# GpSimd masks 75 instead of 48 of 128 attention blocks, chosen by a table, in a new order of stages

### What is the reference?

```python
x = x + tanh(g_xattn[0]) * fake_quant(layernorm(x)) @ fake_quant(ctx)
x = x + tanh(g_ffn[0]) * (layernorm(x) @ W_base.T + b_base + 0.5 * fourier_adapters(layernorm(x)))
# third block: 32 heads of 16, 8 key/value groups
query, key, value = layernorm(x) @ w_q.T, ctx @ w_k.T, ctx @ w_v.T
scores = einsum('bghnd,bgsd->bghns', query, key) / 4.0
scores = where(mask, scores, finfo.min)          # mask: 256 x 512
out = einsum('bghns,bgsd->bghnd', softmax(scores), value)
x = x + tanh(g_xattn[1]) * out @ w_out.T
# fourth block: ternary weights, activations rounded to 8 bits
gated = relu(bitlinear(xn, w_gate))**2 * bitlinear(xn, w_up)
x = x + tanh(g_ffn[1]) * bitlinear(gated, w_down)
```

### What does the change do?

`by_keep` is now a look-up in a table that names, for each of the 32 chunks, which of its four blocks GpSimd masks: 75 blocks in all, in chunks 0, 1 and 3 to 31. The other 53 keep the added matmul. The 0/1 array is made in two parts: blocks 0 and 2 in a buffer of their own (`keep_even`, made in the preparation), blocks 1 and 3 in `product` (made at step 22). `pv` of one block number waits for the exponentials of the last chunk of its four unless that block is GpSimd's, and for the last GpSimd block of that number among the four chunks. The stride of the values shrinks from 24 to 18 elements, while the width that `pv` reads stays 32. The order of nearly all stages around the attention is new: in the preparation, of loads too, and in the steps.

```diff
@@ -53,7 +53,7 @@
 FCH = ((0, 512), (512, 512), (1024, FF - 1024))
 NE, R0, R1 = 3, 32, 8
 RR = R0 + R1
-VW, VS = 32, 24
+VW, VS = 32, 18
 NCHUNK = NT * NG
@@ -74,90 +74,86 @@
 PREPARATION = [
-    ("load_wkv",), ("vones",), ("scalars",), ("load_x", 0), ("products",), ("xstats", 0), ("ln0", 0, 1),
-    ("ln0", 0, 2), ("load_x", 1), ("ln0", 0, 3), ("ln0", 0, 4), ("ln0", 0, 5), ("load_ctx", 0), ("warm", 0, 0, 42),
-    ("load_ctx", 2), ("warm", 0, 1, 60), ("warm", 0, 4, 10), ("load_ctx", 1), ("xstats", 1), ("cquant", 0),
...
+    ("load_wkv",), ("warm", 0, 0, 42), ("load_x", 0), ("warm", 0, 1, 60), ("scalars",), ("products",), ("xstats", 0),
+    ("load_adapters",), ("ln0", 0, 1), ("ln0", 0, 2), ("ln0", 0, 3), ("load_ctx", 1), ("load_ctx", 0), ("load_x", 2),
+    ("vones",), ("k", 1, 0), ("k", 1, 1), ("adapters",), ("load_ctx", 2), ("ln0", 0, 4), ("ln0", 0, 5), ("xstats", 1),
+    ("load_ctxT", 4), ("load_x", 1), ("cquant", 0), ("q1T", 0), ("csum", 0), ("load_ctx", 3), ("ln0q", 0),
+    ("xstats", 2), ("xstats", 3), ("load_ctxT", 5), ("ln0", 1, 1), ("r", 0), ("ln0", 1, 2), ("ln0", 1, 3),
+    ("load_ctxT", 0), ("ln0", 1, 4), ("load_x", 3), ("p", 0), ("ln1", 0, 0), ("ln1", 0, 1), ("vt",), ("ln0", 1, 5),
+    ("ln1", 0, 2), ("ln1", 0, 3), ("load_dft", 0), ("load_wT", 0), ("ln0q", 1), ("load_ctxT", 1), ("pick",),
+    ("ln0r", 1), ("k", 0, 0), ("load_dft", 1), ("warm", 0, 4, 10), ("k", 0, 1), ("we",), ("load_enc",),
+    ("load_bias",), ("q1T", 1), ("load_wT", 3), ("load_wT", 1), ("ln1", 0, 4), ("ln1", 0, 5), ("hT", 0, 1),
...
+    ("p", 1), ("ln0r", 2), ("keepT", 0), ("ln0", 3, 5), ("load_wT", 2), ("load_ctxT", 2), ("load_mask",),
+    ("y0", 0, 0), ("y0", 0, 1), ("fabs", 0, 0), ("y0up", 0), ("ln2", 0, 0), ("ln2", 0, 1), ("y0", 0, 2), ("y0", 0, 3),
+    ("load_gate",), ("load_ctxT", 3), ("ln2", 0, 2), ("ln2", 0, 3), ("k", 0, 3), ("ln2", 0, 4), ("fabs", 0, 1),
...
 FILL = {
...
-    30: [("p", 3), ("oT", 0)], 34: [("aT", 0, 0), ("fscale", 1)], 38: [("keepT",), ("fround", 1, 0)],
...
+    7: [("ksplit", 1), ("q", 1, 0), ("q", 1, 1), ("r", 3), ("fclamp", 0, 1), ("fclamp", 0, 2)],
+    9: [("fternary", 0, 3)], 10: [("fload", 1), ("vcopy", 1), ("q", 1, 2), ("q", 1, 3), ("p", 3)],
+    14: [("ln1", 2, 0)], 15: [("ln1", 2, 1)], 16: [("ln1", 2, 2)], 19: [("ln1", 2, 3)],
+    20: [("ln1", 2, 4), ("ln1", 2, 5)], 22: [("bias", 2), ("keepT", 1)], 23: [("hT", 2, 1), ("qsplit", 1)],
...
 }
 CLAMPED = (2,)
 S_BANKS, T_BANKS = 3, 2
-KEEP_FROM = 8
-KEEP_ST = (0, 2)
+KEPT = "2 2 - 0123 012 0123 03 2 123 13 013 3 0123 0 012 23 0123 023 013 23 0123 023 0 123 012 2 2 23 012 023 123 3".split()
 
 
 def by_keep(c, s):
-    return c >= KEEP_FROM and s in KEEP_ST
+    return str(s) in KEPT[c]
 
 
 def blocks(t):
@@ -310,7 +306,8 @@
         product = sb("product", [P, D], F32)
         hid_qTs = (sb("hid_qT", [P, FT, P], BF16)[:, :, :],
                    stage_w[:, FF + FT * P // 2:FF + FT * P].bitcast(BF16).rearrange("p (k n) -> p k n", k=FT))
-        keep = product[:, :].bitcast(I32).rearrange("p (a s q) -> p a s q", a=SQ // P, s=len(KEEP_ST))
+        keep_even = sb("keep_even", [P, D], I32)
+        keeps = [a.rearrange("p (a s q) -> p a s q", a=SQ // P, s=2) for a in (keep_even[:, :], product[:, :].bitcast(I32))]
         alive = sb("alive", [P, SQ // P], F32)
         qs = sb("qs", [P, D], F32)
         parts = sb("parts", [P, 3, D], BF16)
@@ -586,12 +583,12 @@
                 elif kind == "keep":
 
                     c, i = stage[1:]
-                    if KEEPS.index(stage) == 0:
-                        wait_drained(pool, ("keepT",))
+                    if stage == [k for k in KEEPS if k[2] % 2 == i % 2][0]:
+                        wait_drained(pool, ("keepT", i % 2))
                     wait_drained(pool, ("t", c, i))
                     p = pt[:, c % 4, i, :].bitcast(I32).rearrange("p (h q) -> p h q", h=HG)
                     nt = c // NG % (SQ // P)
-                    nc.gpsimd.tensor_tensor(p, p, keep[:, nt, KEEP_ST.index(i):KEEP_ST.index(i) + 1, :].broadcast_to([P, HG, P]),
+                    nc.gpsimd.tensor_tensor(p, p, keeps[i % 2][:, nt, i // 2:i // 2 + 1, :].broadcast_to([P, HG, P]),
                                             ALU.mult).then_inc(kept, 1)
                 elif kind == "maxsplit":
 
@@ -817,8 +814,8 @@
                     pe.wait_ge(consts_ready, 1)
                     o = free_bank(pe, stage)[:, 0:256].bitcast(BF16)
                     for n in range(SQ // P):
-                        for i, st in enumerate(KEEP_ST):
-                            k = len(KEEP_ST) * n + i
+                        for i, st in enumerate((t, t + 2)):
+                            k = 2 * n + i
                             last = tr(o[:, k * P:(k + 1) * P], maskb[:, n, st * P:(st + 1) * P], ident_b[:, 0, :])
                     last.then_inc(fill(stage), 1)
                 elif kind == "pv":
@@ -828,10 +825,10 @@
                         wait_drained(pe, ("v", b))
                         o = free_bank(pe, ("o", sc))
                     o = bank[USE[("o", sc)][0]]
-                    if by_keep(4 * sc + 3, s):
-                        pe.wait_ge(kept, KEEPS.index(("keep", 4 * sc + 3, s)) + 1)
-                    else:
+                    if not by_keep(4 * sc + 3, s):
                         wait_drained(pe, ("t", 4 * sc + 3, s))
+                    for c in [c for c in range(4 * sc, 4 * sc + 4) if by_keep(c, s)][-1:]:
+                        pe.wait_ge(kept, KEEPS.index(("keep", c, s)) + 1)
                     for gi in range(4):
                         v0 = ((b * ST + s) * NG + (sc % 2) * 4 + gi) * VS
                         i = mm(o[gi * VW:(gi + 1) * VW, :], vflat[:, v0:v0 + VW], pt[:, gi, s, :],
@@ -1243,8 +1240,9 @@
                 elif kind == "keepT":
 
                     o = wait_filled(dve, stage)[:, 0:256].bitcast(BF16)
-                    dve.wait_ge(first_added, 2 * (NT - 1))
-                    v.tensor_scalar(keep.rearrange("p a s q -> p (a s q)"), o, -1.0, 1.0, ALU.max, ALU.add).then_inc(drain(stage), 1)
+                    if t:
+                        dve.wait_ge(first_added, 2 * (NT - 1))
+                    v.tensor_scalar(keeps[t].rearrange("p a s q -> p (a s q)"), o, -1.0, 1.0, ALU.max, ALU.add).then_inc(drain(stage), 1)
                 elif kind == "s":
                     j = stage[1]
                     c, hh = j // 4, j % 4
```

More of the change, by code:

```diff
@@ L76 @@
 PREPARATION = [
-    ("load_wkv",), ("vones",), ("scalars",), ("load_x", 0), ("products",), ("xstats", 0), ("ln0", 0, 1),
-    ("ln0", 0, 2), ("load_x", 1), ("ln0", 0, 3), ("ln0", 0, 4), ("ln0", 0, 5), ("load_ctx", 0), ("warm", 0, 0, 42),
-    ("load_ctx", 2), ("warm", 0, 1, 60), ("warm", 0, 4, 10), ("load_ctx", 1), ("xstats", 1), ("cquant", 0),
-    ("ln0q", 0), ("xstats", 2), ("xstats", 3), ("ln0", 1, 1), ("load_ctxT", 5), ("load_ctxT", 4), ("adapters",),
[8 rows of a table removed]
-    ("k", 0, 3), ("load_wT", 0), ("fsum", 0), ("load_gate",), ("load_ctxT", 1), ("load_ctxT", 6), ("load_ctxT", 2),
@@ new lines @@
+    ("ln1", 0, 2), ("ln1", 0, 3), ("load_dft", 0), ("load_wT", 0), ("ln0q", 1), ("load_ctxT", 1), ("pick",),
[3 rows of a table added]
+    ("p", 1), ("ln0r", 2), ("keepT", 0), ("ln0", 3, 5), ("load_wT", 2), ("load_ctxT", 2), ("load_mask",),
+    ("y0", 0, 0), ("y0", 0, 1), ("fabs", 0, 0), ("y0up", 0), ("ln2", 0, 0), ("ln2", 0, 1), ("y0", 0, 2), ("y0", 0, 3),
+    ("load_gate",), ("load_ctxT", 3), ("ln2", 0, 2), ("ln2", 0, 3), ("k", 0, 3), ("ln2", 0, 4), ("fabs", 0, 1),
+    ("fabs", 0, 2), ("load_ctx", 4), ("fabs", 0, 3), ("load_ctxT", 7), ("v", 0, 0), ("fsum", 0), ("load_wq",),
[4 rows of a table added]
@@ L98 @@
+    ("fternary", 0, 0), ("fround", 0, 2), ("fround", 0, 3), ("q1T", 2), ("y0", 1, 0), ("y0", 1, 1), ("fclamp", 0, 0),
+    ("y0", 1, 2), ("y0", 1, 3), ("qpick", 0, 0), ("qpick", 0, 1), ("r", 2),
 ]
 FILL = {
[5 rows of a table removed]
[L106 to L109, removed]
@@ L110 @@
-    30: [("p", 3), ("oT", 0)], 34: [("aT", 0, 0), ("fscale", 1)], 38: [("keepT",), ("fround", 1, 0)],
-    39: [("fround", 1, 1)], 41: [("fternary", 1, 0), ("fround", 1, 2)], 43: [("ln2", 2, 5)],
[5 rows of a table removed]
-    57: [("hT", 3, 1)], 58: [("fternary", 1, 1), ("fternary", 1, 2), ("fload", 2), ("fternary", 1, 3), ("ln3", 0, 2)],
[11 rows of a table removed]
-    104: [("fround", 2, 0), ("fround", 2, 1), ("hidden", 0, 0)],
-    105: [("fround", 2, 2), ("fround", 2, 3), ("ln3", 1, 5), ("ln3", 1, 6), ("fclamp", 2, 1)],
-    107: [("fternary", 2, 0)], 108: [("hidden", 0, 1)], 110: [("y1", 2, 0)], 112: [("ffactors", 1)],
@@ L132 @@
-    114: [("gu", 0, 2, 0)], 116: [("oT", 5)], 118: [("aT", 2, 1), ("ffactors", 0)], 119: [("gu", 0, 2, 1)],
-    120: [("hidden", 0, 2), ("fq", 0, 0)], 121: [("fclamp", 2, 2), ("fclamp", 2, 3), ("fternary", 2, 1)],
[18 rows of a table removed]
[12 rows of a table added]
+    35: [("aT", 0, 0), ("fclamp", 0, 3)], 36: [("fclamp", 1, 0)], 37: [("fclamp", 1, 1)],
```

(6 more changed lines are left out.)

### What did one profiled run look like?

The page is one execution under the profiler, slowest core; times in us unless marked ns, Lnnn a source line. Parts: engine busy times, 40 slices in busy tenths (PEclk is TensorE's granted clock), DMA queues, the critical chain, the costliest instruction groups (busy, mean ns, idle before and its releaser), DMA issues.

```text
span 252.9 us, 4671 instructions
## 1 busy us (share of the span) xinstructions
PE 237.6 (94%) x1450; PEld 122.2 (48%) x1472; DVE 206.9 (82%) x592; ACT 187.4 (74%) x317; POOL 123.2 (49%) x177
## 2 busy tenths in 40 slices
PE   8686999999999999999999999999999999998984
PEld 8522449857543353565354375335335245443532
DVE  1788858588996696897989866989799878899995
ACT  2364696897898999685977988669789989445632
POOL 7004864634350037584786374548998786300000
PEclk9889799999999999999999999999999999999999
DMA  5999961674862930001891000900000000000004
GB/s 174 355 386 441 389 260 35 139 164 117 348 170 66 155 145 3 1 1 45 145 392 64 4 0 21 166 3 1 4 1 0 3 0 0 3 1 0 0 3 166
DMA packets 9154, 27.63 MB, mean 109 GB/s; under 512 B 1514, under 2 KB 4122, under 8 KB 7882
## 3 DMA queue, kind: packets, MB, share of 16 engines
q1 hardware_dynamic: 8698, 21.63, 29.3%
q0 software_dynamic: 288, 5.70, 5.9%
q10 hardware_dynamic: 144, 0.00, 0.0%
HBM read 23.87 MB, written 3.41 MB: 108 GB/s over the span
## 4 chain that ended last, share of the span: by engine, by line
PE 59%; DVE 14%; ACT 9%; issue 7%; POOL 4%; DMA 3%; SPq 2%; DVEq 0%; ACTq 0%; POOLq 0%
PE bank L837 10%; PE bank L809 9%; PE bank L786 8%; PE bank L812 4%; PE bank L718 4%; PE bank L860 4%; PE bank L728 4%; ACT big L1032 3%; DMA big<-in_ctx 3%; PE bank L878 3%; POOL big L594 3%; PE bank L676 2%; PE bank L897 2%; PE bank L795 2%; DVE junk L1259 1%
## 5 line engine op out<-in xcount | busy, mean ns | idle before, releaser
L1259 DVE CUSTOM_DVE_ANT_0 junk<-bank,maskb 128x512 bf16<-128x512 f32 x128 | 82.8, 686 | 12.9 <-PE bank L786 12.4
L1032 ACT ACTIVATE big<-bank 128x512 f32<-128x512 f32 x128 | 73.9, 596 | 17.2 <-PE bank L809 11.2
L594 POOL TENSOR_TENSOR big<-big,product 128x512 int32<-128x512 int32 x48 | 61.6, 1285 | 33.0 <-ACT big L1032 32.6
L809 PE MATMUL bank<-qst,kst 99*128 99x512 bf16 x128 | 48.8, 382 | 0.5
L786 PE MATMUL bank<-kst,qst 96*128 96x512 bf16 x128 | 48.3, 382 | 0.7 <-DVE mx L1259 0.4
L837 PE MATMUL bank<-big,vp 128*32 128x512 f32 x256 | 30.6, 598 | 1.0 <-POOL big L594 0.4
L604 POOL TENSOR_TENSOR mx<-mx 128x4 f32<-128x4 f32 x64 | 14.2, 223 | 23.5 <-DVE mx L1259 21.3
L812 PE MATMUL bank<-ident_b,maskb 128*128 128x512 bf16 x65 | 24.7, 380 | 0.0
L786 PEld LDWEIGHTS bank<-kst,qst 96*128 96x128 bf16 x128 | 12.7, 99 | 22.0 <-issue 10.8
L809 PEld LDWEIGHTS bank<-qst,kst 99*128 99x128 bf16 x128 | 12.4, 97 | 19.1 <-ACT big L1032 9.3
L638 POOL TENSOR_SCALAR stage_w<-stage_w,wscale 128x1376 f32<-128x1376 f32 (+1 forms) x12 | 18.4, 1542 | 5.3 <-DVE wscale L1381 5.3
(11 more groups left out here) (191 smaller groups left out, 412.5 us busy)
## 6 DMA issues: line engine op xcount, KB each, us to landing
stage_w<-in_w_down POOLq DMA_DIRECT2D x1, 2816.0 KB, 9.8
stage_w<-in_w_gate SPq DMA_DIRECT2D x1, 2752.0 KB, 15.2
stage_w<-in_w_up POOLq DMA_DIRECT2D x1, 2752.0 KB, 11.1
qst<-q_parts SPq DMA_DIRECT2D x18, 128.0 KB, 4.9
big<-in_ctxT SPq DMA_DIRECT2D x8, 256.0 KB, 15.3
q_parts<-parts SPq DMA_DIRECT2D x12, 128.0 KB
x<-in_x SPq DMA_DIRECT2D x4, 256.0 KB, 6.3
big<-in_ctx SPq DMA_DIRECT2D x4, 256.0 KB, 6.7
```

The source lines that it names most:

```text
L594: nc.gpsimd.tensor_tensor(p, p, keep[:, nt, KEEP_ST.index(i):KEEP_ST.index(i) + 1, :].broadcast_to([P, HG, P]), ALU.mult).then_inc(kept, 1)
L809: i = mm(o[:, :], kst[0:KM, b, g, s * P:(s + 1) * P], qst[0:KM, tile % 2, g * HG:(g + 1) * HG, :], start=True, stop=by_keep(c, s))
L1032: fn(pt[:, c % 4, s, :], o[:, :], ACT.Exp).then_inc(drain(stage), 1)
L1259: v.tensor_tensor_reduce(junk[:, j % 2, :], o[:, :], maskb[:, tb(c // NG)[1], :], 1.0, HIDE, ALU.add, ALU.max, mx_parts[:, c % 3, 0, hh:hh ...
```

### What were the times without the change?

| | before |
|---|---|
| median of three runs | 252.97 us |
| the profiled execution's own time | 254.72 us |
| its span in the profile | 252.9 us |
| PE busy | 237.6 us (94%) |
| DVE busy | 206.9 us (82%) |
| ACT busy | 187.4 us (74%) |
| POOL busy | 123.2 us (49%) |
| shares of the chain that ended last | PE 59%, DVE 14%, ACT 9%, issue 7%, POOL 4%, DMA 3% |

### What did the forecast say?

The prediction took PE to bound the attention: 253.0 us, minus 5.9 for mask matmuls, plus 2 for GpSimd waits, plus 1 for loads, minus 1 for the order, gave about 249.0 us, range 245.5 to 253.0.

### Faster or slower?

The kernel now needs 2.9% less time.

The kernel after takes 246.44 us (median of 4 runs, 245.8 to 246.78) against 253.31 us before (median of 4). The ratio is 0.9708, 95% interval 0.9669 to 0.9747. The forecast was 249.0 us, range 245.5 to 253.0.

The account below looks back on a forecast made before the run.

Parts of the forecast that it names:

- 27 mask matmuls at 0.22 us are 5.9 us, all on the path: PE in the attention: mask matmuls fall from 80 to 53, each holding PE about 0.22 us; 5.9 us less.
- GpSimd keeps up on average, and 2 us are given back for waits: GpSimd masking: 27 more blocks, 34.7 us, fit on average; crowded stretches ahead of pv make PE wait, 2 us added.
- The rest of the new order is even, perhaps a microsecond better: Stage order around the attention: fills gaps around ACT and DVE, not priced; even or 1 us less.
- Strongest way to slower: weight rounding queues between masking blocks, 258.5 us: At eight pv stages PE waits about 1.3 us each, plus 1 us load delay: 258.5 us; slower by over 1%: 0.13.
- The loads run up to 1 us later: First 25 us: adapters and x, about 0.3 MB, load ahead of the last context tiles; up to 1 us added.
- The narrower stride of the values changes no shape: Values read by pv: the narrower stride leaves shapes unchanged; no time was counted for it.

### Why was the prediction right, and where its reasons were not?

The likeliest time was 249.0 us, the measured one 246.44, inside the range of 245.5 to 253.0. The direction and the carrying step, fewer mask matmuls on PE, were right; the step that took the order of stages for a small term beside it was not.

**The main cause.** Two effects make the 6.9 us. First, with the new order but only 48 of the table's 75 blocks on GpSimd the kernel took 250.05 us, about 3.3 us under the 253.3 of before, with as much mask work on PE: order and choice of blocks fit each other. In the trace the stretch of the `t` stages fell from 150.4 to 147.0 us, and PE's idle time in it from 2.5 of 150 us to 0.7 of 147; the other half of the 3.4 us was not traced. Second, the other 27 blocks take mask matmuls off PE and bring 3.6 us more, from 250.05 to 246.44 (stretch of `t` from 147.0 to 142.8 us). The split is good to about a microsecond: the interval of the kernel with 48 blocks is 0.9798 to 0.9897 of before.

**27 mask matmuls at 0.22 us are 5.9 us, all on the path.** Right in kind. Measured were 3.6 us by the medians and 4.2 us in the trace; PE's idle time in the stretch rose from 0.7 to 2.0 us again, which is most of the difference to 5.9. With the 2 us that the prediction gave back, its 3.9 us for these blocks came close.

**GpSimd keeps up on average, and 2 us are given back for waits.** The size was a little too large: with GpSimd's 75 operations left out altogether the kernel took 245.2 us, 1.2 us less. But the reason, the average, was wrong. With 75 blocks spread evenly, in the same order, the kernel took 261.4 us, and with blocks 0 and 2 of the first eight chunks added to the old order, where GpSimd had most room on average, 261.1 us. Only the right places work.

**The rest of the new order is even, perhaps a microsecond better.** This step failed. The order is a condition of the gain: the new table in the old order took 269.3 us, and the old 48 blocks in the new order 259.9 us. Both parts of the change, each alone, make the kernel slower; only together are they faster. So there is no price of the order by itself: the 3.3 us above hold for the order together with a choice of blocks that fits it. That the forecast came out although this was left out is in part luck, since nothing in the profile before could show that the two were fitted.

**Strongest way to slower: weight rounding queues between masking blocks, 258.5 us.** This mechanism is real, and the change was spared it by placement. With the four roundings of the third weight moved back to where they stood before (steps 104 and 105, not 101, 111 and 116), 254.4 us were measured, 8.0 us more, all of it between 176 and 192 us. PE waited 2.05 and 2.30 us ahead of `pv`, and the granted clock was 0.58 from 183 to 190 us. The prediction had priced the wait but not the clock behind it. The same place, where masking stands behind roundings of the third weight, holds the largest single loss of each of the three kernels with an unfitted pair: 7.8 us with the new table in the old order, 6.2 us with the old blocks in the new order, 6.3 us with the even pattern. The table shows the fit: chunks 25 and 26, masked at steps 111 to 118 where three of the roundings now stand, have one block each, chunk 24 three and chunk 27 two.

**The loads run up to 1 us later.** Not shown either way. In the profiles the first `t` stage started 1.4 us earlier, but eight matmuls at 24 us can account for that: they took 5.35 us in the profiled execution of before and 3.60 in that of after, and with the same old preparation they also took 3.65 us in another kernel. PE was busy 20.07 us of the first 25 instead of 18.12, at a granted clock of 0.86 instead of 0.93, so part of that is the same work done slower. The new preparation in front of the old steps took 255.9 us and started its first `t` stage no earlier than before, at 64.9 us, with seven stages put into the first step to make it run. The old preparation in front of the new steps took 250.75 us, with a wait for the mask that belongs to my placing of one stage. A longer burst of warm-up matmuls in the old preparation did not move the time (254.0 us). What the new preparation is worth by itself stays open.

**The narrower stride of the values changes no shape.** Right as far as the pages show: `pv` matmuls 598 ns, their weight loads 109 ns, before and after.

### What carries over to other kernels?

When work moves to an engine that serves several others through one queue in order, its average load says little: read what stands in front of each short operation that the busiest engine waits for, and choose block by block. A table and an order that were fitted together have to be judged together; here each alone cost 6 to 16 us and the pair won 7. To find where an order fails, compare the starts of one repeated stage in two profiles: a loss of 14 us showed its largest part, 6 us, in one stretch of 14. Small DVE operations with two tensor inputs beside a busy GpSimd are worth rewriting as tensor_scalar with a per-partition scalar: in the kernel with 79 blocks on GpSimd a mean of 0.38 us fell to 0.21 us, and the time from 250.55 to 248.45 us. Where GpSimd does not disturb them the rewriting costs about 0.05 us each (0.16 to 0.21 us).

### What did the runs show of the hardware?

**DVE and GpSimd hold each other up, whichever comes second.** In the kernel after, and in the kernel with four more blocks on GpSimd (79, which took 250.55 us), the same two operations meet. First after, then the other:

```profile
55.83 0.55 DVE L1120 TENSOR_SCALAR h<-x,moments_pre,newton_pre 128x512 f32<-128x512 f32 x1
55.94 1.58 POOL L608 TENSOR_TENSOR x<-x,h 128x512 f32<-128x512 f32 x1 [3.02 <-ACT h L956]
```

```profile
57.12 1.27 POOL L608 TENSOR_TENSOR x<-x,h 128x512 f32<-128x512 f32 x1 [3.88 <-ACT h L956]
57.19 1.49 DVE L1120 TENSOR_SCALAR h<-x,moments_pre,newton_pre 128x512 f32<-128x512 f32 x1
```

In after DVE comes 0.11 us earlier, takes its 0.55 us, and GpSimd takes 1.58 instead of 1.27. In the other GpSimd comes 0.07 us earlier, and DVE takes 1.49 instead of 0.55. PE waits for this result, 0.77 us in that kernel. So a shift of a tenth of a microsecond decides over nearly one. Both kernels have the same stages up to here, and no masking has run yet: the shift is one between executions, not the work of the four blocks. Which operations are affected is seen by the means with the masking left out and beside it: `scalar_tensor_tensor` on one column 155 to 160 ns and up to 377; `tensor_scalar` on one column with two per-partition scalars 271 and 272 ns; the masked maximum, which reads PSUM and SBUF, 686 and 685 ns. The Trainium skill says it in "SBUF — State Buffer", section "SBUF: two separate sides": DVE and GpSimd share a pair of ports under an exclusive lock, held for a whole instruction, which on DVE's side concerns operations in a 2-port mode or with two SBUF inputs (the latter only beside a GpSimd operation that reads SBUF, as the masking does). The numbers above agree, in both directions, though the second operation ended 0.13 us (GpSimd) and 0.26 us (DVE) sooner than the rest of the first and its own undisturbed time add up to.

**A wait of PE can be paid twice.** Behind waits of 2.05 and 2.30 us the score matmuls started 0.42 us apart instead of 0.22 until 188.6 us, at a granted clock of 0.58 over those 7 us, which is mostly the lower of the two levels, 1.2 GHz. With the old preparation in front of the new steps one wait of 2.69 us was followed by eight matmuls in 5.35 instead of 3.66 us. It does not come with every such wait: behind the same idle stretch of 2.25 us eight other matmuls took 5.35 us in one profile and 3.65 us in another.
